# Latent attention over 16 head pairs: probabilities of query blocks 2 and 3 turned by VectorE in 32x32 squares and moved by 12 transfers, query exchanges issued from ScalarE's queue

**Trace summary.** How to read it: one execution, slowest core, us unless ns; L and a number is a source line. 1 busy time by engine, 2 the same in 40 slices (tenths; PEclk the granted TensorE clock), 3 DMA queues, 4 the chain that set the end, 5 groups by cost and what they waited for, 6 DMA issues and landing times.

```text
span 697.8 us, 11245 instructions
## 1 busy us (share of the span) xinstructions
PE 663.3 (95%) x3439; PEld 467.3 (67%) x3439; DVE 532.8 (76%) x1193; ACT 449.6 (64%) x960; POOL 436.2 (63%) x390
## 2 busy tenths in 40 slices
PE   7977999999999999999999999999999999997796
PEld 3565767676767676767777676767676776664674
DVE  1578778787878787978887787878787878777574
ACT  1368757685848585767767675858585867563623
POOL 1008949595867777685949495858677686403550
PEclk9999999999999999999999999999999999999999
DMA  8445546363646455454546363636454553651003
GB/s 301 124 102 181 138 123 162 112 160 120 153 124 149 137 127 161 107 142 124 140 122 148 114 157 120 158 125 147 128 144 145 120 135 98 188 155 27 1 1 120
DMA packets 76154, 91.37 MB, mean 131 GB/s; under 512 B 10816, under 2 KB 59328, under 8 KB 75840
## 3 DMA queue, kind: packets, MB, share of 16 engines
q1 hardware_dynamic: 76096, 90.66, 48.3%
HBM read 35.83 MB, written 2.23 MB: 55 GB/s over the span
## 4 chain that ended last, share of the span: by engine, by line
PE 76%; DVE 12%; ACT 4%; DMA 2%; SPq 2%; issue 2%; POOL 1%; ACTq 0%; DVEq 0%; POOLq 0%
PE bank_ps L588 17%; PE bank_ps L564 11%; PE bank_ps L568 8%; PE bank_ps L566 8%; PE bank_ps L579 5%; DVE bank_ps L1160 3%; DVE y L1207 3%; PE bank_ps L611 3%; PE bank_ps L704 2%; PE bank_ps L597 2%; PE bank_ps L545 2%; PE bank_ps L546 2%; PE bank_ps L547 2%; PE bank_ps L613 2%; PE bank_ps L612 2%
## 5 line engine op out<-in xcount | busy, mean ns | idle before, releaser
L1160 DVE CUSTOM_DVE_ANT_0 bank_ps<-bank_ps,maskrow 128x128 f32<-128x128 f32 (+7 forms) x256 | 195.4, 763 | 106.8 <-PE bank_ps L568 105.9
L878 ACT ACTIVATE far_sb<-bank_ps,low_col 128x1024 f32<-128x1024 f32 (+3 forms) x128 | 122.5, 957 | 108.7 <-DVE low_col L1160 108.2
L588 PE MATMUL bank_ps<-turned,values 128*64 128x512 f32 (+3 forms) x768 | 141.1, 496 | 1.3 <-issue 1.1
L564 PE MATMUL bank_ps<-key_hi,q_hi 128*128 128x512 f32 (+5 forms) x384 | 121.3, 370 | 9.1 <-ACT far_sb L878 3.8
L1180 DVE STREAM_TRANSPOSE far_sb<-far_sb 128x1024 f32<-128x1024 f32 (+3 forms) x124 | 128.0, 1042 | 0.5
L1043 POOL TENSOR_TENSOR q_lo<-raw,q_hi 128x512 fp32r<-128x512 f32 x60 | 76.6, 1288 | 66.9 <-ACT q_hi L833 65.5
L564 PEld LDWEIGHTS bank_ps<-key_hi,q_hi 128*128 128x128 f32 x384 | 67.7, 188 | 73.2 <-issue 52.7
L566 PE MATMUL bank_ps<-key_lo,q_hi 128*128 128x512 f32 (+5 forms) x384 | 110.5, 342 | 0.0
L568 PE MATMUL bank_ps<-key_hi,q_lo 128*128 128x512 f32 (+5 forms) x384 | 110.4, 341 | 0.0
L1032 POOL TENSOR_TENSOR swp<-swp,cos_sin 64x512 f32<-64x512 f32 x60 | 76.9, 1282 | 51.9 <-DMA swp<-raw 47.7
L588 PEld LDWEIGHTS bank_ps<-turned,values 128*64 128x64 f32 x768 | 48.6, 136 | 63.9 <-issue 57.1
(11 more groups left out here) (162 smaller groups left out, 1090.4 us busy)
## 6 DMA issues: line engine op xcount, KB each, us to landing
turned<-far_sb SPq DMA_DIRECT2D x192, 128.0 KB, 2.3
turned<-far_sb SPq DMA_DIRECT2D x180, 96.0 KB, 2.2
qw_sb<-in_qw SPq DMA_DIRECT2D x16, 576.0 KB, 4.8
ow_sb<-in_ow SPq DMA_DIRECT2D x16, 576.0 KB, 5.2
swp<-raw SPq DMA_DIRECT2D x128, 64.0 KB, 2.0
att<-inv_rows SPq DMA_DIRECT2D x64, 128.0 KB, 2.9
y<-in_x SPq DMA_DIRECT2D x1, 2048.0 KB, 8.8
out<-turned SPq DMA_DIRECT2D x8, 256.0 KB, 2.0
```

Of the source, the lines that this page charges most:

```text
L564: pe.matmul(o, q_hi[:, h, qs], key_hi[:, h, keys], start=True, stop=False)
L588: mm = pe.matmul(bank_ps[R * h:R * h + R, ATT_BANK, s:], values[:, j, :], src, start=(j == 0), stop=(j == 4 * c + 3))
L878: act.activation(o, scores, ACT.Exp, scale=-1.0, bias=low_col[:, u:u + 1], accum_out=sum_col[:, u // 8, column(u):column(u) + 1]).then_inc ...
L1160: dve.tensor_tensor_reduce(out=o, in0=o, in1=maskrow[:, S - width(u):], scale=-SCALE, scalar=BIG, op0=ALU.add, op1=ALU.min, accum_out=low_ ...
```

**Timings so far.**

| | before |
|---|---|
| median of 3 runs (lowest to highest) | 703.85 us (701.55 to 704.11) |
| profiled execution: its own time, span | 699.57 us, 697.8 us |
| TensorE busy | 663.3 us, 95% |
| VectorE busy | 532.8 us, 76% |
| ScalarE busy | 449.6 us, 64% |
| GpSimd busy | 436.2 us, 63% |
| granted clock of TensorE | 0.999 |

**Reference program.**

```python
c_q = x @ w_q_down                                  # 1024 x 192
q_nope, q_rope = c_q @ w_q_up_nope, rope(c_q @ w_q_up_rope)   # 32 heads of 128 and of 64
c_kv, k_rope = x @ w_kv_down, rope(x @ w_k_rope)    # 1024 x 64 each, one for all heads
q_lat = einsum('hsd,hdr->hsr', q_nope, w_uk)
scores = (q_lat @ c_kv.T + q_rope @ k_rope.T) / sqrt(192)     # 32 x 1024 x 1024, causal
probs = softmax(where(causal, scores, lowest))
out_lat = probs @ c_kv
attn = concat_heads(einsum('hsr,hdr->hsd', out_lat, w_uv)) @ w_out
x1 = layernorm(x + attn)
# then: x1 @ W_base.T + bias + top-2-of-8 low-rank experts, added to x1, layernorm
```

**Modification.** Units 4 to 7 (query blocks 2 and 3) are now far units as well: their exponentials go to the new tile `far_first`, VectorE turns them in squares of 32 one slot later, 12 more transfers on SyncE's queue and 4 copies by ScalarE (`keep_first`) bring the squares to `turned0`, which has a packed layout now. Units 0 and 1, 2 and 3 are still turned by TensorE, and all four are copied out by ScalarE. In the last pair units 8 to 11, and now also 4 to 7, are turned by VectorE; units 12 to 15 stay with TensorE there. The exchanges of the queries (8 transfers a pair) are issued from ScalarE's queue, the inverse's second `invert` stands one slot earlier, and SyncE's transfers are put in a new order. Left out of the diff are only the changes of the carved scratch space that follow from the new shape of `turned0`.

```diff
--- before.py
+++ after.py
@@ -32,6 +32,7 @@
 
 UNITS = 2 * T
 LAG = 2
+NEAR, LAST_FAR = 4, 12
 ST_W = 256
 UNF = 16
 BIG = 3.0e38
@@ -42,7 +43,12 @@
 
 
 def far(pair, u):
-    return u >= T and (pair < PAIRS - 1 or block_of(u) >= 6)
+    return u >= NEAR and (pair < PAIRS - 1 or u < LAST_FAR)
+
+
+def far_count(pair, u):
+
+    return (UNITS - NEAR) * pair + u - NEAR + 1
 
 
 def width(u):
@@ -99,7 +105,7 @@
 
     if name[0] == "t":
         unit, c = (int(n) for n in name[1:].split("_"))
-        return "dve" if c == 1 or unit in (1, 3, 5) else "act"
+        return "dve" if c == 1 else "act"
     return {"a": "raw", "b": "raw", "k": "key", "v": "act"}.get(name[0].lower(), "dve")
 
 
@@ -166,9 +172,10 @@
         key_lo = sb("key_lo", [P, 2, S], F32R)
         q_hi = sb("q_hi", [P, 2, S], F32R)
         q_lo = sb("q_lo", [P, 2, S], F32R)
-        probs_sb = sb("probs_sb", [P, 4, 4 * P])
+        probs_sb = sb("probs_sb", [P, NEAR, 2 * P])
         far_sb = [sb("far_sb0", [P, 4, 4, 8 * 32]), sb("far_sb1", [P, 4, 4, 6 * 32])]
-        turned0 = sb("turned0", [P, 2, 4, BANK])
+        far_first = sb("far_first", [P, 4, 2, 7 * 32])
+        turned0 = sb("turned0", [P, 4, 2, 13 * 32])
         turned1 = sb("turned1", [P, 8, 4, 8 * 32])
         raw = sb("raw", [P, 2, 2, BANK])
         swp = sb("swp", [P, 2, BANK])
@@ -280,33 +287,46 @@
 
 
 
+
         def far_probs(u):
-            return far_sb[(u - T) // 4][:, 2 * (block_of(u) % 2) + u % 2, :, 0:32 * (block_of(u) + 1)]
+            i, h = block_of(u), u % 2
+            if i < 4:
+                return far_first[:, :, h, 96 * (i - 2):96 * (i - 2) + 32 * (i + 1)]
+            return far_sb[(u - T) // 4][:, 2 * (i % 2) + h, :, 0:32 * (i + 1)]
 
         def far_group(batch, a, b):
 
+            if batch == 2:
+                return far_first[32 * a:32 * a + 32, b, :, :]
             return far_sb[batch][32 * a:32 * a + 32, :, b, :]
 
         def far_home(batch, a, b):
+            if batch == 2:
+                return turned0[32 * b:32 * b + 32, a, :, 6 * 32:13 * 32]
             return turned1[32 * b:32 * b + 32, 4 - 4 * batch:8 - 4 * batch, a, 0:32 * (8 - 2 * batch)]
 
         def probs(u):
-            if u < T:
-                return probs_sb[:, u % 4, 0:width(u)]
+            if u < NEAR:
+                return probs_sb[:, u, 0:width(u)]
             return far_sb[1][:, 2 * (block_of(u) % 2) + u % 2, :, :].rearrange("p b n -> p (b n)")[:, 0:width(u)]
 
         def turned(unit, c):
 
             i, h = block_of(unit), unit % 2
             if i < 4:
-                return turned0[:, h, 0:i + 1, i * P:(i + 1) * P]
+                return turned0[:, :, h, 96 * i:96 * i + 32 * (i + 1)].rearrange("p a (j q) -> p j a q", q=32)
             lo, hi = (0, 4) if c == 0 else (4, i + 1)
             return turned1[:, 2 * i - 8 + h, :, :].rearrange("p a (j q) -> p j a q", q=32)[:, lo:hi, :, :]
 
-        def laid(o, unit, n):
-
-            if block_of(unit) < 4:
-                return o.rearrange("p (j q) -> p j q", j=n)
+        def turned_keys(c, h, j):
+
+            if c == 0:
+                places = turned0[:, :, h, :].rearrange("p a (x q) -> p a x q", q=32)
+                return places[:, :, 4 * j:10 + j:3, :].rearrange("p a x q -> p x a q")
+            return turned1[:, 2 * max(j - 4, 0) + h::2, :, 32 * j:32 * j + 32]
+
+        def laid(o, n):
+
             return o.rearrange("p (j a q) -> p j a q", j=n, q=32)
 
         def blocks(unit, c):
@@ -347,9 +367,10 @@
         masked = sem("masked")
         exped = sem("exped")
         far_turned = sem("far_turned")
-        far_moved = [sem("far_moved0"), sem("far_moved1")]
+        far_moved = [sem(f"far_moved{n}") for n in range(3)]
         far_kept = sem("far_kept")
         near_kept = sem("near_kept")
+        first_kept = sem("first_kept")
         inverted = sem("inverted")
         inv_ready = sem("inv_ready")
         inv_written = sem("inv_written")
@@ -394,22 +415,23 @@
 
         block = ctx.enter_context(nc.Block())
 
+        def turn_rope(queue, dst, src, h, signal):
+
+            lo = R * (1 - h)
+            a, b = slice(lo, lo + 32), slice(lo + 32, lo + R)
+            queue.dma_start(dst[a, :], src[b, :]).then_inc(signal, 16)
+            queue.dma_start(dst[b, :], src[a, :]).then_inc(signal, 16)
+
         @block.sync
         def _(sp):
-            def turn_rope(dst, src, h, signal):
-
-                lo = R * (1 - h)
-                a, b = slice(lo, lo + 32), slice(lo + 32, lo + R)
-                sp.dma_start(dst[a, :], src[b, :]).then_inc(signal, 16)
-                sp.dma_start(dst[b, :], src[a, :]).then_inc(signal, 16)
-
-            def turn_query(n, c, h):
-                sp.wait_ge(raw_set, 4 * n + 2 * c + h + 1)
-                turn_rope(swp[:, c, :], raw[:, c, h, :], h, q_turned[c][h])
+            def turn_first(c, h):
+
+                sp.wait_ge(raw_set, 2 * c + h + 1)
+                turn_rope(sp, swp[:, c, :], raw[:, c, h, :], h, q_turned[c][h])
 
             def turn_key(c):
                 sp.wait_ge(key_raw, c + 1)
-                turn_rope(key_swp[:, half(c)], key_raw_sb[:, half(c)], c, key_turned[c])
+                turn_rope(sp, key_swp[:, half(c)], key_raw_sb[:, half(c)], c, key_turned[c])
 
             def place_keys(c):
 
@@ -422,9 +444,9 @@
 
             def move_far(n, batch, lo=0, hi=12):
 
-                sp.wait_ge(far_turned, 8 * n + 4 * batch + 4)
+                sp.wait_ge(far_turned, far_count(n, (11, 15, 7)[batch]))
                 if n >= 1:
-                    sp.wait_ge(att_done, 2 * n)
+                    sp.wait_ge(att_done, 2 * n - batch // 2)
                 for a, b in [(a, b) for b in range(4) for a in range(4) if a != b][lo:hi]:
                     sp.dma_start(far_home(batch, a, b), far_group(batch, a, b)).then_inc(far_moved[batch], 16)
 
@@ -456,16 +478,16 @@
             sp.wait_ge(job_done, done_at(None, "m"))
             sp.dma_start(qw_sb[:, :], qw[1, :, :]).then_inc(ld_qw, 16)
             turn_key(0)
-            turn_query(0, 0, 0)
-            turn_query(0, 0, 1)
+            turn_first(0, 0)
+            turn_first(0, 1)
             place_keys(0)
             turn_key(1)
             sp.dma_start(ow_sb[:, :], ow[0, :, :]).then_inc(ld_ow, 16)
 
             for g in range(PAIRS):
                 if g == 0:
-                    turn_query(0, 1, 0)
-                    turn_query(0, 1, 1)
+                    turn_first(1, 0)
+                    turn_first(1, 1)
                     place_keys(1)
                 if g == PAIRS - 1:
                     n = KD * D
@@ -474,13 +496,8 @@
                     sp.dma_start(up_w, ffn_w[:, n + KD * HW:]).then_inc(ld_ffn, 16)
                     sp.dma_start(hr_w, ffn_w[:, n:n + KD * HW].rearrange("p (k n) -> p k n", k=KD)).then_inc(ld_ffn, 16)
                 if g >= 1:
-                    move_far(g - 1, 1, 0, 8)
-                    if g + 1 < PAIRS:
-                        turn_query(g + 1, 0, 0)
-                        turn_query(g + 1, 0, 1)
-                    move_far(g - 1, 1, 8, 12)
+                    move_far(g - 1, 1)
                     write_inverse(g - 1, 1)
-                    read_inverse(g - 1, 1)
                 if g + 2 < PAIRS:
                     sp.wait_ge(st_rot_lo, 2 * (g + 1) + 2)
                     sp.wait_ge(job_done, done_at(g, "m"))
@@ -488,6 +505,7 @@
                 if g >= 1:
                     sp.wait_ge(job_done, done_at(g, "n"))
                     sp.dma_start(ow_sb[:, :], ow[g, :, :]).then_inc(ld_ow, 16)
+                    read_inverse(g - 1, 1)
                 if g == 1:
                     sp.dma_start(rank_sb[:, :, :], rank_tab.rearrange("p (i e) -> p i e", e=NE)).then_inc(ld_ffn, 16)
                 if g == PAIRS - 1:
@@ -495,16 +513,17 @@
                     sp.dma_start(base_w, ffn_w[:, 0:KD * D].rearrange("p (k n) -> p k n", k=KD)).then_inc(ld_ffn, 16)
                     sp.dma_start(bias_sb, bias.partition_broadcast(P).rearrange("p a s -> p (a s)")).then_inc(ld_ffn, 16)
                 if g == 0:
-                    turn_query(1, 0, 0)
-                    turn_query(1, 0, 1)
                     sp.wait_ge(job_done, done_at(0, "v_1"))
                     sp.dma_start(y[:, :, :], xres.rearrange("(i p) d -> p i d", p=P)).then_inc(ld_y, 16)
+                move_far(g, 2)
                 write_inverse(g, 0)
-                read_inverse(g, 0)
                 if g + 1 < PAIRS:
-                    turn_query(g + 1, 1, 0)
-                    turn_query(g + 1, 1, 1)
-                move_far(g, 0)
+                    move_far(g, 0, 0, 4)
+                    read_inverse(g, 0)
+                    move_far(g, 0, 4, 12)
+                else:
+                    read_inverse(g, 0)
+                    move_far(g, 0)
             write_inverse(PAIRS - 1, 1)
             read_inverse(PAIRS - 1, 1)
             for i in range(T):
@@ -584,8 +603,7 @@
                 for j in range(lo, hi):
```

(52 more changed lines are left out.)

**Effect.** The edit saved 1.2% of the run time.

| | before | after |
|---|---|---|
| median of the runs beside each other (lowest to highest) | 702.7 us (701.34 to 704.11) | 693.65 us (692.9 to 695.73) |
| ratio after to before, 95% interval | | 0.9878 (0.9852 to 0.9903) |
| profiled execution: its own time, span | 699.57, 697.8 us | 694.35, 692.5 us |
| TensorE, VectorE, ScalarE busy | 663.3, 532.8, 449.6 us | 651.3, 545.6, 468.2 us |
| mean granted clock of TensorE | 0.999 | 0.988 |

What follows compares the result with a forecast made beforehand. TensorE was taken to set the pace, busy 36.87 of a pair's 37.0 us. Saving 1.54 less 0.3 less 0.4 is 0.8 us a pair, 13 us, less 1 in the last pair: 692 us, range 680 to 706.

Steps and rivals of the forecast that it cites:

- The gain: Steady pairs, TensorE: removing the transposes of units 4 to 7 frees 1.54 us a pair, 24.6 us over 16 pairs.
- VectorE: Slots 5 to 8: about 1 us a pair more work for VectorE loses some 0.3 us of the saving.
- ScalarE: Around slot 15: own work near even, but issuing eight transfers delays exponentials that scores wait for, charged 0.4 us a pair.
- the moves: Steady pairs: the twelve new moves have eight slots to land and cost nothing.
- The last pair: Last pair: the twelve new moves cost a little there, 1 us.

**Why the prediction was right, and what it had wrong.**

A pair of heads is worked in 16 slots, 0 to 15, one for each block of queries of one head; TensorE's scores of a slot wait for ScalarE's exponentials of two slots before, and the next pair's queries are made in slots 4, 5, 12 and 13. ScalarE copies them out of PSUM (the query copy), an exchange of two transfers swaps their rotary halves, and GpSimd works on them from there. The moves are the transfers that bring VectorE's squares to their places, 36 a pair and 24 before; the four new copies are ScalarE's, for the squares that stay on their partitions. The slot lengths below are medians over pairs 2 to 14, taken from the starts of the score matmuls.

The forecast was 692 us, with 680 to 706 as its range, and the kernel took 693.65. The main cause of the outcome is the one that was named: VectorE's squares take 14 transposes a pair off TensorE, which sets the pace, and the slots in which they stood got 1.56 us shorter in each steady pair, of which 0.96 was left for the pair (37.13 to 36.17). But that the sum came so near is in part luck: it charged 0.7 us a pair to VectorE and to ScalarE's issue, which cost nothing that can be seen, while 0.62 was lost to GpSimd, which was not in it. It forecast 12 us of gain, and 9.05 came.

**The gain, right.** The transposes of units 4 to 7 were priced at 1.54 us a pair from the chain of waits. Slots 6 to 9, where they stood, went from 9.73 to 8.17 us: 1.56. The lesson in it is which number was taken. TensorE's busy time for all transposes was 55.7 us for 320, 0.174 each, which would have given 2.4 us a pair; what they held the chain for, 0.11 each, was what came off.

**VectorE, wrong.** The forecast was that VectorE's added work, about 1 us a pair, would cost 0.3 us in slots 5 to 8. The size was right: its stream transposes of 384 and 512 columns took 0.57 and 0.71 us (0.45 and 0.6 estimated) and its busy time rose from 30.00 to 30.77 us in a steady pair. But it cost nothing. Slots 6 to 9 gave the full price of the transposes, though from 299.80 to 309.30, in those slots and the first 1.3 us of slot 10, VectorE was busy for 8.74 of 9.50 us. That scores wait only for the exponentials of two units earlier is the likely reason, and was not tested. With one copy of ScalarE moved behind the query copy, and VectorE's work as it was, the pair took 35.55 us, 1.58 less than before the change: nothing is left over for a loss to VectorE.

```profile
299.80:309.30 9.50, 9.50 (x42) 6.27 (x40) 8.74 (x18) 5.32 (x12) 8.80 (x10) 1.00 0.89 250
```

**ScalarE, wrong.** Its own work was forecast as near even and rose by 1.2 us a pair, from 25.83 to 26.99. For the issue of the exchanges 0.4 us a pair was charged, to exponentials that it would delay in slots 13 to 0. Those four slots took 9.85 us before and 9.83 after, and the 1.58 us of the run with the one copy moved leave nothing for it either. Each issue held ScalarE's queue for 0.5 to 0.6 us, but beside an activation already under way. What the step did not see is the other side, what the exchanges would meet on SyncE's queue with 12 more moves. Put back on it, behind all 12 moves of a batch and the loads next to them, an exchange was issued 9.0 us after its query copy, the steady pair went to 40.0 us and the kernel to 752.73 us. So in that order the move of the exchanges to ScalarE's queue carries the change rather than taxing it; whether a better order on SyncE's queue would have done as well was not run.

In its section on key constraints the Trainium skill's page "Trainium Kernel Development and Optimization" says that transfers from the different queues share the same 16 engines, and that issuing from several "only saves the sequencer's issue time". By that rule the two placements differ by the issue time alone. The traces agree in the main, and show how large it can become for a transfer at the end of the line: 9.0 us until it was issued, and 59 us over the kernel.

**The missing term: GpSimd, 0.62 us a pair.** GpSimd was not in the sum, since it was busy for only 27 of 37 us. But its work on the second query half runs without a gap from the landing of the exchange to the weights that slot 4 of the next pair needs. The change started that chain 1.24 us later against the slots: 0.73 because the fourth of the new copies stands ahead of the query copy in ScalarE's order, 0.5 because it took longer from the query copy to GpSimd's start. Slots 4 and 5 grew from 3.90 to 4.52 us. With that one copy of 0.57 us put behind the query copy, the slots fell to 3.92, the steady pair from 36.17 to 35.55 and the kernel to 685.31 us, with no work taken away. So this order had cost 8.3 us, a third of the 24.6 us that the transposes were worth; 7.6 us of it lie in pairs 2 to 14. The other 0.5 us goes with the moves, which in the forecast cost nothing in the steady pairs. In the changed kernel they begin between the exchange's two transfers, and from its issue to GpSimd's start it takes 3.26 us; it was 2.74 before, and 2.71 in the run with the copy put back, where the moves begin behind both. No run changed that alone.

**The last pair, too small.** 1 us was allowed for moves that land late; the pair lost 4.2 us up to its last slot, and not to the moves. ScalarE stood for 3.14 us at a wait for the feed-forward weights, as it had before, but now two of the new copies that TensorE needs in slot 13 were behind it. With the wait and the conversion two slots later the kernel took 690.62 us, 3.0 less, a part of it because the clock did not fall there. Slot 13 still took 4.84 us, against 2.92 before the change, and what TensorE waited for was the fourth new copy.

**The first pair, not foreseen.** Without the transposes TensorE stood idle for 3.22 us (1.82 before) while the keys landed, the granted clock fell to half for 6.8 us, and the first pair got 2.9 us longer; the forecast had no term for it. With 15 useless transposes in that gap the clock stayed at full speed there and the first pair took 35.46 us and not 37.67, although TensorE did more; the kernel's 693.12 us are within the spread of both. The Trainium skill's page "TensorE: Matmul & The Clock Gate", section "What's actually happening", puts it so: "the default state is throttled, and activity releases the throttle"; the run with the filled gap agrees.

**What to carry to other kernels.**

Price work taken off the busiest engine by what it holds in the chain, not by its busy time, and then look for the engine whose work is a gapless chain from one landing to one consumer: a mean load of 27 in 37 us hid the one that took back 40% of the gain. When copies or issues are added to an in-order queue, ask for each what now stands behind it, since reordering one copy of 0.57 us was worth 8.3 us here. When transfers are added, lay out the queue's issues in order (0.65 us each here) before anything else, and see that no urgent one stands behind bulk moves: a queue that issued for 32 of 40 us still cost 59 us.

**What the hardware showed unexpectedly.**

- Issuing a transfer took ScalarE's queue 0.5 to 0.6 us, as on SyncE's, but it ran beside the activation under way and the slots did not grow.
- A TensorE that had less to do was granted less clock: the mean was 0.984 to 0.988 in four executions after the change and 0.991 to 0.999 in eight before it, and the trace after has falls of 3.4 or 6.8 us in the first pairs and in the last. With one gap filled it was 0.991 to 0.993, though the fall in the last pair then lasted 6.8 us and not 3.4; why it did stays open.
- An exchange took 0.5 us longer from its issue to its use, 3.26 us against 2.71 and 2.74, where another queue's moves began between its two transfers.
